# Routed experts of a mixture layer: the down product in float32r parts

### What does this kernel compute?

```python
def _L0_ffn_ref(hidden_states, gate_w, shared_gate_w, shared_up_w, shared_down_w, routed_gate_w, routed_up_w, routed_down_w):
    # H = 256 (row width), I = 512 (hidden width), E = 32 experts, 8 x 1024 rows
    b, s, h = hidden_states.shape
    x = hidden_states.reshape(-1, h)
    shared_out = _swiglu(x, shared_gate_w, shared_up_w, shared_down_w)
    logits = x @ gate_w
    topk_ids = jnp.argmax(logits, axis=-1)
    topk_val = jnp.max(logits, axis=-1)
    scores = jax.nn.sigmoid(topk_val)[:, None]
    xs = x * scores
    tokens_per_expert = jnp.zeros((E,), jnp.int32).at[topk_ids].add(1)
    order = jnp.argsort(topk_ids)
    sorted_x = xs[order]
    g = _grouped_mm(sorted_x, routed_gate_w, tokens_per_expert)
    u = _grouped_mm(sorted_x, routed_up_w, tokens_per_expert)
    d = _grouped_mm(jax.nn.silu(g) * u, routed_down_w, tokens_per_expert)
    inv = jnp.argsort(order)
    routed_out = d[inv]
    return (shared_out + routed_out).reshape(b, s, h)
```

### Which lines change?

The down weights are loaded into one buffer, raw_down, and POOL splits them as a third part behind the gate and up weights, with a copy in place of the addition of zero. The product between is split too: ScalarE writes its leading part a_hi, VectorE the rest a_lo. The down product becomes three float32r products for each of the four chunks. w_ready counts three parts for each expert, and the gate and up products wait for all three. TensorE loads each tile's expert once for its two uses, ahead of the step's work, and takes the slot as its parity.

```diff
--- before.py
+++ after.py
@@ -1366,24 +1366,24 @@
 
     raw = [sb(f"raw{n}", [P, 2 * W3]) for n in range(2)]
 
-    w_hi, w_lo = sb("w_hi", [P, 2, 2 * W3], F32R), sb("w_lo", [P, 2, 2 * W3], F32R)
-    w_down = sb("w_down", [P, 2, W3])
-    nought = sb("nought", [P, 1])
+    raw_down = sb("raw_down", [P, W3])
+    w_hi, w_lo = sb("w_hi", [P, 2, WEL], F32R), sb("w_lo", [P, 2, WEL], F32R)
     rows = [sb(f"r_rows{n}", [P, 2, E]) for n in range(U // 2)]
     x_hi = [sb(f"x_hi{n}", [P, EC, P], F32R) for n in range(2)]
     x_lo = [sb(f"x_lo{n}", [P, EC, P], F32R) for n in range(2)]
     act_g = [sb(f"r_act_g{n}", [P, I]) for n in range(2)]
     prod = [sb(f"r_prod{n}", [P, I]) for n in range(2)]
-    aT = [sb(f"aT{n}", [P, IC, P]) for n in range(2)]
+    a_hi = [sb(f"r_a_hi{n}", [P, IC, P], F32R) for n in range(2)]
+    a_lo = [sb(f"r_a_lo{n}", [P, IC, P], F32R) for n in range(2)]
     ys = [sb(f"r_ys{n}", [P, 2, E]) for n in range(U // 2)]
     pG, pU = [ps(f"G{n}") for n in range(2)], [ps(f"U{n}") for n in range(2)]
     pX = [ps(f"X{n}") for n in range(2)]
     pA, pD = ps("A"), ps("D")
-    names = "turned xhi xlo gu_done silu_done mul_done aturned a_out down_done y_out"
+    names = "turned xhi xlo gu_done silu_done mul_done aturned ahi alo down_done y_out"
     s = {n: sem(n) for n in names.split()}
     rows_in, y_stored = [sem(f"rows_in{n}") for n in range(U // 2)], [sem(f"y_stored{n}") for n in range(U // 2)]
     raw_in = [[sem(f"raw_in{n}{j}") for j in range(3)] for n in range(2)]
-    w_lead, w_ready, down_in, nought_set, noted = sem("w_lead"), sem("w_ready"), sem("down_in"), sem("nought_set"), g["noted"]
+    w_lead, w_ready, noted = sem("w_lead"), sem("w_ready"), g["noted"]
 
     def wait(eng, name, value):
         if not isinstance(value, int) or value > 0:
@@ -1419,12 +1419,11 @@
                 w = rw_d[bass.ds(e, 1), :, :].rearrange("a p w -> p (a w)")
                 for j in range(2):
                     if not isinstance(e, int):
-                        sp.wait_ge(w_ready, e * 2 + (j - 3))
+                        sp.wait_ge(w_ready, e * 3 + (j - 5))
                     sp.dma_start(raw[k][:, j * W3:(j + 1) * W3], w[:, j * W3:(j + 1) * W3]).then_inc(raw_in[k][j], 16)
-                if not isinstance(e, int):
-                    first_tile = sp.value_load(start_i[0:1, bass.ds(e - 1, 1)], min_val=1, max_val=SLOT_TILES)
-                    sp.wait_ge(s["down_done"], first_tile)
-                sp.dma_start(w_down[:, k, :], w[:, 2 * W3:3 * W3]).then_inc(raw_in[k][2], 16)
+                if not isinstance(e, int) or e:
+                    sp.wait_ge(w_ready, e * 3)
+                sp.dma_start(raw_down[:, :], w[:, 2 * W3:3 * W3]).then_inc(raw_in[k][2], 16)
 
             load(0, 0, 0)
             load(1, 1, 0)
@@ -1440,21 +1439,20 @@
 
                 if not isinstance(e, int):
                     first_tile = pool.value_load(start_i[0:1, bass.ds(e - 1, 1)], min_val=1, max_val=SLOT_TILES)
-                for j in range(2):
+                for j in range(3):
                     w = slice(j * W3, (j + 1) * W3)
                     pool.wait_ge(raw_in[k][j], n * 16 + 16)
                     if not isinstance(e, int):
                         if j == 0:
                             pool.wait_ge(s["gu_done"], first_tile)
+                        if j == 2:
+                            pool.wait_ge(s["down_done"], first_tile)
                         apart(pool, noted, e)
-                    pool.tensor_tensor(w_hi[:, k, w], raw[k][:, w], nought[:, :].broadcast_to([P, W3]), ALU.add).then_inc(w_lead, 1)
-                    pool.wait_ge(w_lead, e * 2 + (j + 1))
-                    pool.tensor_tensor(w_lo[:, k, w], raw[k][:, w], w_hi[:, k, w], ALU.subtract).then_inc(w_ready, 1)
-                pool.wait_ge(raw_in[k][2], n * 16 + 16)
-                pool.sem_inc(down_in, 1)
-
-            pool.memset(nought[:, :], 0.0).then_inc(nought_set, 1)
-            pool.wait_ge(nought_set, 1)
+                    source = raw[k][:, w] if j < 2 else raw_down[:, :]
+                    pool.tensor_copy(w_hi[:, k, w], source).then_inc(w_lead, 1)
+                    pool.wait_ge(w_lead, e * 3 + (j + 1))
+                    pool.tensor_tensor(w_lo[:, k, w], source, w_hi[:, k, w], ALU.subtract).then_inc(w_ready, 1)
+
             split(0, 0, 0)
             split(1, 1, 0)
             with pool.Fori(1, X // 2) as n:
@@ -1470,16 +1468,15 @@
                     mm = pe.transpose(pX[k % 2][:, c * P:c * P + P], rows[k // 2][:, k % 2, c * P:c * P + P], ident[:, :])
                 mm.then_inc(s["turned"], 1)
 
-            def tile_slot(it, k):
-                return pe.value_load(parity_i[0:1, bass.ds(it * U + k, 1)], min_val=0, max_val=1)
-
             def weights(w, slot, at, n):
                 return w[:, bass.ds(slot, 1), at:at + n].rearrange("p a w -> p (a w)")
 
-            def gate_up(it, k):
-                expert = pe.value_load(expert_i[0:1, bass.ds(it * U + k, 1)], min_val=0, max_val=X - 1)
-                slot = tile_slot(it, k)
-                pe.wait_ge(w_ready, expert * 2 + 2)
+            def tile_expert(it, k):
+                return pe.value_load(expert_i[0:1, bass.ds(it * U + k, 1)], min_val=0, max_val=X - 1)
+
+            def gate_up(it, k, expert):
+                slot = expert % 2
+                pe.wait_ge(w_ready, expert * 3 + 3)
                 wait(pe, "xlo", through(it, k))
                 wait(pe, "mul_done", through(it, k - 2))
                 for m, out in ((0, pG[k % 2]), (1, pU[k % 2])):
@@ -1491,33 +1488,36 @@
 
             def turn_product(it, k):
                 wait(pe, "mul_done", through(it, k))
-                wait(pe, "a_out", through(it, k - 1))
+                wait(pe, "alo", through(it, k - 1))
                 for j in range(IC):
                     mm = pe.transpose(pA[:, j * P:j * P + P], prod[k % 2][:, j * P:j * P + P], ident[:, :])
                 mm.then_inc(s["aturned"], 1)
 
-            def down(it, k):
-                slot = tile_slot(it, k)
-                expert = pe.value_load(expert_i[0:1, bass.ds(it * U + k, 1)], min_val=0, max_val=X - 1)
-                pe.wait_ge(down_in, expert + 1)
-                wait(pe, "a_out", through(it, k))
+            def down(it, k, expert):
+                slot = expert % 2
+                wait(pe, "alo", through(it, k))
                 wait(pe, "y_out", through(it, k - 1))
                 for j in range(IC):
-                    mm = pe.matmul(pD[:, 0:E], aT[k % 2][:, j, :], w_down[:, bass.ds(slot, 1), j * E:(j + 1) * E].rearrange("p a w -> p (a w)"),
-                                   start=j == 0, stop=j == IC - 1)
+                    at = 2 * W3 + j * E
+                    mm = mm3(pe, pD[:, 0:E], (a_hi[k % 2][:, j, :], a_lo[k % 2][:, j, :]),
+                             (weights(w_hi, slot, at, E), weights(w_lo, slot, at, E)), j == 0, j == IC - 1)
                 mm.then_inc(s["down_done"], 1)
 
             def body(it, first, last):
+                experts = {}
                 for k in range(U - 1 if last else U):
                     behind = lambda lag: (first and k < lag) or (last and k >= lag)
+                    for lag in (1, 3):
+                        if not behind(lag) and k - lag not in experts:
+                            experts[k - lag] = tile_expert(it, k - lag)
                     if not last:
                         turn(it, k)
                     if not behind(1):
-                        gate_up(it, k - 1)
+                        gate_up(it, k - 1, experts[k - 1])
                     if not behind(2):
                         turn_product(it, k - 2)
                     if not behind(3):
-                        down(it, k - 3)
+                        down(it, k - 3, experts[k - 3])
             rounds(pe, body)
 
         @block.scalar
@@ -1551,7 +1551,7 @@
                         j = k - 2
                         wait(act, "aturned", through(it, j))
                         wait(act, "down_done", through(it, j - 2))
-                        act.activation(aT[j % 2][:, :, :], pA[:, :].rearrange("p (j l) -> p j l", j=IC), ACT.Copy).then_inc(s["a_out"], 1)
+                        act.activation(a_hi[j % 2][:, :, :], pA[:, :].rearrange("p (j l) -> p j l", j=IC), ACT.Copy).then_inc(s["ahi"], 1)
                     if not behind(3):
                         j = k - 3
                         h = j % U // 2
@@ -1585,6 +1585,11 @@
                         wait(dve, "silu_done", through(it, j))
                         wait(dve, "aturned", through(it, j - 2))
                         dve.tensor_tensor(prod[j % 2][:, :], pU[j % 2][:, :], act_g[j % 2][:, :], ALU.mult).then_inc(s["mul_done"], 1)
+                    if not behind(2):
+                        j = k - 2
+                        wait(dve, "ahi", through(it, j))
+                        dve.tensor_tensor(a_lo[j % 2][:, :, :], pA[:, :].rearrange("p (j l) -> p j l", j=IC),
```

(1 more changed line is left out.)

### What does the profiler show before the change?

One profiled execution on the slowest core, in us unless ns is written; L12 is line 12 of the kernel. 1 busy time (PEld: TensorE's weight loads), 2 busy tenths in 40 slices (PEclk: granted clock), 3 DMA queues, 4 the chain that ended last, 5 costly groups with the idle time before them and its releaser, 6 DMA issues. The chain is left out here.

```text
span 1630.9 us, 31859 instructions
## 1 busy us (share of the span) xinstructions
PE 1336.8 (82%) x10035; PEld 1126.6 (69%) x10037; DVE 753.6 (46%) x1480; ACT 636.5 (39%) x1149; POOL 796.1 (49%) x689
## 2 busy tenths in 40 slices
PE   2578788878797979782589969988999999988997
PEld 0467677767676767672378757877878778767886
DVE  4266656565656565653577641211211112114766
ACT  0444565656565656552123222322333223222332
POOL 1223454545454545453126766555665565605564
PEclk7788998999999999995699989999999999998999
DMA  6600020202020202002114553444444443413543
GB/s 197 211 2 1 14 72 15 72 13 71 13 71 13 71 10 74 7 25 90 65 55 137 168 178 128 149 154 167 154 148 148 154 161 122 162 59 104 165 139 109
DMA packets 94617, 157.63 MB, mean 97 GB/s; under 512 B 7512, under 2 KB 72536, under 8 KB 94304
## 3 DMA queue, kind: packets, MB, share of 16 engines
q1 hardware_dynamic: 59872, 99.70, 18.2%
q0 software_dynamic: 11008, 33.57, 6.3%
q10 hardware_dynamic: 23680, 23.60, 4.4%
HBM read 103.85 MB, written 52.99 MB: 96 GB/s over the span
## 5 line engine op out<-in xcount | busy, mean ns | idle before, releaser
L1450 POOL TENSOR_TENSOR w_hi<-raw,nought 128x1024 fp32r<-128x1024 f32 x64 | 121.2, 1893 | 181.8 <-DMA raw<-in_rw 168.5
L1587 DVE TENSOR_TENSOR r_prod<-r_U,r_act_g 128x512 f32<-128x512 f32 x84 | 58.1, 692 | 264.2 <-ACT r_act_g L1549 264.2
L1506 PE MATMUL r_D<-w_down,aT 128*128 x672 | 159.2, 380 | 1.6 <-ACT r_ys L1563 1.6
L1452 POOL TENSOR_TENSOR w_lo<-raw,w_hi 128x1024 fp32r<-128x1024 f32 x64 | 151.6, 2368 | 5.0
L1549 ACT ACTIVATE r_act_g<-r_G 128x512 f32<-128x512 f32 x84 | 50.2, 597 | 244.8 <-PE r_U L87 244.8
L690 POOL TENSOR_SCALAR_AFFINE_SELECT A<-A 128x1536 f32<-128x1536 f32 x64 | 99.1, 1548 | 81.4 <-ACT A L627 81.4
L1506 PEld LDWEIGHTS r_D<-w_down,aT 128*128 128x128 f32 x672 | 121.3, 191 | 15.3 <-issue 2.3
L85 PE MATMUL pQ<-h_hi,wq_lo 128*128 128x256 f32 x264 | 86.9, 329 | 47.8 <-DVE h_lo L731 33.3
L1065 POOL DMA_INDIRECT slot_rows<-s_to_scale,s_where x64 | 72.8, 1137 | 84.7 <-DVE s_where L1216 66.7
L699 POOL TENSOR_TENSOR h2s<-xn,sc 128x512 f32<-128x512 f32 x32 | 40.5, 1267 | 143.1 <-ACT xn L577 129.3
L669 POOL TENSOR_TENSOR q_odd_even<-qT,odd_even 128x256 f32<-128x256 f32 x132 | 78.3, 617 | 65.2 <-DVE qT L746 64.6
(11 more groups left out here) (212 smaller groups left out, 3952.5 us busy)
## 6 DMA issues: line engine op xcount, KB each, us to landing
raw<-in_rw SPq DMA_DIRECT2D x64, 512.0 KB, 5.4
w_down<-in_rw SPq DMA_DIRECT2D x32, 512.0 KB, 3.7
slot_rows<-X SPq DMA_DIRECT2D x24, 512.0 KB, 6.4
r_rows<-slot_rows ACTq DMA_DIRECT2D x44, 256.0 KB, 2.9
slot_results<-r_ys ACTq DMA_DIRECT2D x42, 256.0 KB, 2.9
X<-in_x SPq DMA_DIRECT2D x8, 1024.0 KB, 12.6
h_rows<-h POOLq DMA_DIRECT2D x32, 256.0 KB, 2.6
s_rows<-h_rows SPq DMA_DIRECT2D x16, 512.0 KB, 4.4
```

Source lines behind the costliest of these rows:

```text
L1450: pool.tensor_tensor(w_hi[:, k, w], raw[k][:, w], nought[:, :].broadcast_to([P, W3]), ALU.add).then_inc(w_lead, 1)
L1452: pool.tensor_tensor(w_lo[:, k, w], raw[k][:, w], w_hi[:, k, w], ALU.subtract).then_inc(w_ready, 1)
L1506: mm = pe.matmul(pD[:, 0:E], aT[k % 2][:, j, :], w_down[:, bass.ds(slot, 1), j * E:(j + 1) * E].rearrange("p a w -> p (a w)"), start=j == ...
L1587: dve.tensor_tensor(prod[j % 2][:, :], pU[j % 2][:, :], act_g[j % 2][:, :], ALU.mult).then_inc(s["mul_done"], 1)
```

### What were the times without the change?

| what | value |
|---|---|
| median of 3 runs | 1632.05 us |
| the profiled execution, its own time | 1632.89 us |
| its span in the profile | 1630.9 us |
| PE busy over the span | 1336.8 us (82%) |
| POOL busy over the span | 796.1 us (49%) |
| DVE, ACT busy over the span | 753.6 us, 636.5 us |
| routed stage, first split to last gate product | 972.6 to about 1453 us |
| from 1200 to 1300 us, of 100 us: PE, POOL, DVE, ACT busy | 93.9, 58.2, 20.1, 31.9 us |
| granted TensorE clock from 1200 to 1300 us | 1.00 |
| idle time of PE before the gate products, ended by POOL's w_lo | 29.8 us in 7 waits, the longest 7.2 us |
| spacing of successive loads of w_down, from the third on | 10.4 to 11.0 us eight times, 13.9 and 14.2 us, the other nineteen 15.4 to 21.3 us |

### Did it help?

The kernel now needs 1.7% more time.

The changed kernel takes 1660.44 us (median of 4 runs, 1658.71 to 1664.39) against 1630.85 us for the kernel before beside it: a ratio of 1.0174, 95% interval 1.0158 to 1.0190. The forecast was 1622 us. The profiled execution took 1659.11 us, its span is 1657.0 us, and the routed stage holds the whole difference.

The account below looks back on a forecast made before the run. TensorE was taken to set the routed stage's pace, about 5.2 us of matmuls a tile, 84 tiles. The sum 1632 - 23 - 27 + 35 + 4 = 1621 was taken as 1622 us, range 1609 to 1650.

Parts of the forecast that it names:

- The down product saves 0.25 to 0.30 us a tile, 23 us: Routed stage, TensorE: twelve float32r instructions take 1.43 us where eight fp32 ones took 1.73 us, about 23 us less.
- VectorE's new subtraction and the loaded registers are off the path: VectorE's added subtraction and TensorE's register loads were claimed to add no time to the kernel.
- The waits of the kernel before go: TensorE's w_lo waits, from raw weights loaded late: some 22 us go, with about 5 us of half clock.
- The new wait behind two tiles, about 3.4 us: Gate and up products wait for POOL's third part, copy 1.05 us and subtraction 2.37 us, when two tiles lie between.
- Ten such waits, 35 us: Routed stage: about ten experts have two tiles, each with a wait of about 3.4 us, 35 us added.
- No half clock in the likely case; it comes only after waits over 3.7 us: TensorE behind the new waits: 3.4 us waits cost no clock; 4.3 us ones would cost some 20 us of half clock.
- 3.5 us more at the start: Start of the routed stage: the added wait for the third part costs 3.5 us more.
- The slower side, about 1650 us: POOL's copy costs 1.89 us, waits become 4.3 us, half clock some 20 us: about 1650 us; slower given 0.28.

### Why was the prediction wrong?

The main cause of the 29.6 us loss: the gate and up products wait for all three parts of the expert's split weights, though they read two. The third part's buffer is released by the down product of the expert before last, which runs two tiles behind the gate product. With two tiles between, TensorE stands while POOL copies and subtracts, fifteen times for 3.59 to 3.84 us, 56 us in all, and behind thirteen of these waits its clock falls, which costs 27 us more. With that one wait moved to the down product the kernel took 1577.47 us instead of 1660.44, faster than the kernel before by 3.3%.

The rows that bear on the clock are the first gate matmuls behind a wait, from timelines of PE: 0.79 us at half clock, 0.49 at the full one. In the kernel before (in the second row the clock fell 1.1 us later):

```profile
1301.04 0.49 PE L85 MATMUL r_G<-w_hi,x_lo 128*128 x1 [3.60 <-POOL w_lo L1452]
...
1325.65 0.49 PE L85 MATMUL r_G<-w_hi,x_lo 128*128 x1 [3.21 <-POOL w_lo L1452]
...
1416.40 0.79 PE L85 MATMUL r_G<-w_hi,x_lo 128*128 x1 [3.72 <-POOL w_lo L1452]
```

In the changed kernel:

```profile
1237.71 0.79 PE L85 MATMUL r_G<-w_hi,x_lo 128*128 x1 [3.69 <-POOL w_lo L1454]
...
1334.27 0.49 PE L85 MATMUL r_G<-w_hi,x_lo 128*128 x1 [3.69 <-POOL w_lo L1454]
```

Point by point:

- *The down product saves 0.25 to 0.30 us a tile, 23 us.* Better than that: its matmuls take 1.51 instead of 1.73 us, 0.22 us, but the four transposes ahead (0.08 us) and the gate and up products (0.06 us) came closer too, and the shortest step fell by 0.36 us, 29.8 us over 83 steps.
- *VectorE's new subtraction and the loaded registers are off the path.* The subtraction is: PE waited for it once, for 0.4 us. The loads are not quite: the kernel before with its register loads alone changed took 1628.90 us instead of 1632.79, 3.9 us less. Its shortest step stayed 5.18 us, so they are no part of the shorter step.
- *The waits of the kernel before go.* They did: POOL's wait for raw weights, 168.5 us before, is a single one of 10.6 us at the start. With the one wait moved to the down product, eight waits of 0.3 to 1.1 us are left in front of the gate products besides the start and the end. The half clock that went with the old waits was mis-sized: put at 5 us behind three waits, it was 9.3 us behind four (steps of 8.04, 7.30, 6.74 and 7.90 us instead of 5.18).
- *The new wait behind two tiles, about 3.4 us.* The mechanism was right, the size nearly: the copy took 1.04 us (1.05 was estimated), and the wait 3.59 to 3.84 us. The Trainium skill, "GPSIMD Engine Reference", section 4.1, says that elementwise work with two inputs is about twice as slow on this engine as on VectorE, and that work with one input runs at roughly line rate; the trace fits, with 1.04 us for the copy of 1024 elements and 2.39 us for the subtraction.
- *Ten such waits, 35 us.* This step failed: there were fifteen, 56 us. The count came from the spacing of the w_down loads in the kernel before, where 10.4 to 11.0 us (and 13.9, 14.2) was read as two tiles and everything from 15.4 us as three. But that kernel's own waits stood just behind two-tile experts: two tiles, a wait of 3.2 to 4.5 us and a slow step came to 15.4 to 18.0 us. Four of the spacings were such, and one two-tile expert follows the last load.
- *No half clock in the likely case; it comes only after waits over 3.7 us.* This step failed as well, and cost the most: 26.7 us. Of the fifteen waits ten ended with the first matmul at half clock (0.79 us), three with the fall a few matmuls later, two with none. The granted clock over one such step is 0.61, and the step takes 7.55 instead of 4.85 us. With the gate product waiting for the third part's copy but not for its subtraction, the fifteen waits took 1.2 to 1.4 us, the slow steps went, 25.5 us, and the kernel took 1594.56 us. The 3.7 us was drawn from six waits of the kernel before as if it were a limit: there 3.60 us kept the clock and 3.72 us lost it, though 3.21 us, seen over its whole step of 6.74 us, lost it as well. In the changed kernel 3.59 us lost it and 3.69 us once kept it, and in the kernel before with its register loads alone changed 2.57 us lost it. The Trainium skill, "TensorE: Matmul & The Clock Gate", section "What's actually happening", has two clock states and a watch on the engine's activity that runs free of the kernel's schedule, so that the point of transition varies; the trace agrees, with two waits of 3.69 us, ended at 1237.71 and 1334.27 us, of which the first lost the clock and the second did not.
- *3.5 us more at the start.* 1.4 us: the wait there grew from 7.2 to 8.6 us, since a third part is split there, but each part 0.85 us faster.
- *The slower side, about 1650 us.* It rested on a slow copy, which did not come; most of its price, the clock behind the waits, came without it.

In the sum, 21 us for five waits more and longer ones, 27 us for the clock and 4 us in front of the last gate product (told below), against 7 us of a better step, 4 us more of half clock that went with the old waits and 2 us at the start, turn 1621 into about 1660 us, which is what was measured.

Read from the code and not run: with one tile between two experts the gate product would stand ahead of the very down product that its third part waits for, and the kernel would not go on. This input has no such expert.

### What carries over to other kernels?

A wait belongs at the first instruction that reads the data: counting a late part into the readiness of an early one hands the early user the slowest buffer's schedule, and here turned a gain of 3.3% into a loss of 1.7%. Before counting how often a new wait strikes, take the old waits out of the spacings that are counted, for they hide the short groups. And price an idle TensorE at the wait and the slow step behind it together: here 3.75 us of wait cost 1.8 us more on average.

### What else the runs showed

- Whether the clock falls behind a wait is not settled by the wait's length alone: in front of the gate products 2.57, 3.21 and 3.59 us lost it, while 3.17, 3.61 and one each of 3.60 and 3.69 us kept it. The waits of 0.26 to 1.42 us, in the kernels with the wait moved or shortened, all kept it.
- The transposes stand closer where float32r products follow them: the four transposes of the product to the first down matmul took 0.35 us in the median instead of 0.44, with the same instructions. Why they do was not tried.
- In front of the last gate product, where TensorE leaves its loops, the changed kernel stood for 5.17 us with no releaser in the profile, the two kernels with a moved or shortened wait 4.96 and 5.19, the kernel before 1.53 and the one with the register loads alone changed 0.48. That is 3.6 us of the loss. In the 9 to 10 us up to this point the three with the long stand show three packets of queues of kind "instruction", the other two one; the cause was not tried.
